# A graph attention and feed-forward kernel: fetched keys are added by VectorE instead of through TensorE and ScalarE

**Profile.** The page is one execution under the profiler, slowest core; times in us unless marked ns, Lnnn a source line. Parts: engine busy times, 40 slices in busy tenths (PEclk is TensorE's granted clock), DMA queues, the critical chain, the costliest instruction groups (busy, mean ns, idle before and its releaser), DMA issues. The chain is left out here.

```text
span 1452.1 us, 31310 instructions
## 1 busy us (share of the span) xinstructions
PE 1198.9 (83%) x8087; PEld 958.7 (66%) x8087; DVE 1071.1 (74%) x3296; ACT 666.9 (46%) x1720; POOL 811.5 (56%) x850
## 2 busy tenths in 40 slices
PE   5678787778878884489898989998999997489997
PEld 5566676566666663367676777776777775367776
DVE  9576667666766674358787878778787888779993
ACT  0222322223222321567677767677776772333332
POOL 0077777777777777677776767676666740000000
PEclk9955555665555555689999999999999999699999
DMA  9310111011101110777776777776767790510002
GB/s 208 103 36 29 35 35 35 29 35 35 34 29 35 35 34 31 205 220 215 207 215 182 213 189 205 192 210 191 206 186 208 188 144 1 154 35 11 0 0 89
DMA packets 149260, 161.37 MB, mean 111 GB/s; under 512 B 77542, under 2 KB 126262, under 8 KB 148934
## 3 DMA queue, kind: packets, MB, share of 16 engines
q0 software_dynamic: 40704, 98.60, 25.1%
q1 hardware_dynamic: 104590, 57.69, 14.5%
q10 hardware_dynamic: 3896, 4.37, 1.2%
HBM read 117.02 MB, written 23.43 MB: 97 GB/s over the span
## 5 line engine op out<-in xcount | busy, mean ns | idle before, releaser
L869 POOL DMA_INDIRECT kv<-kv_rows,rec x440 | 424.8, 965 | 180.2 <-issue 129.4
L441 POOL DMA_INDIRECT edge_records<-record,slot x392 | 383.5, 978 | 140.9 <-issue 131.6
L1143 PE MATMUL ps_z<-weighted,onehot 128*128 128x272 f32 x880 | 248.9, 407 | 31.4 <-DVE acc L1069 30.9
L1143 PEld LDWEIGHTS ps_z<-weighted,onehot 128*128 128x128 f32 x880 | 160.5, 193 | 61.6 <-DVE acc L1069 28.8
L633 PEld LDWEIGHTS ps_a<-running,low_rows 128*128 128x128 f32 x784 | 148.1, 286 | 32.9 <-issue 32.9
L633 PE MATMUL ps_a<-running,low_rows 128*128 128x25 f32 x784 | 146.5, 346 | 9.9 <-issue 9.8
L1069 DVE TENSOR_TENSOR acc<-acc,ps_z 128x272 f32 x220 | 94.7, 430 | 65.0 <-issue 37.5
L916 ACT ACTIVATE distance<-iota_row,rec 128x128 f32<-128x128 f32 x440 | 139.3, 390 | 0.3 <-DMA rec<-edge_records 0.3
L1076 DVE TENSOR_TENSOR weighted<-kv,ps_weights 128x1024 f32<-128x1024 f32 x110 | 133.4, 1212 | 3.3 <-ACT weights L922 3.3
L623 PE MATMUL ps_a<-ident_bf,low_b 128*128 128x128 bf16 x392 | 92.4, 288 | 35.8 <-DVE same_before L546 35.8
L1202 PE MATMUL ps_qk<-kv,ident 128*128 128x256 f32 x440 | 118.7, 394 | 3.3 <-DMA kv<-kv_rows,rec 3.3
(11 more groups left out here) (222 smaller groups left out, 2257.6 us busy)
## 6 DMA issues: line engine op xcount, KB each, us to landing
q_pair<-q_sb SPq DMA_DIRECT2D x220, 96.0 KB
rec<-edge_records SPq DMA_DIRECT2D x28, 480.0 KB, 6.1
kv<-kv_rows,rec POOLq DMA_INDIRECT x440
edge_records<-record,slot POOLq DMA_INDIRECT x392, 2.2
kv_rows<-kv_out SPq DMA_DIRECT2D x25, 192.0 KB
x_sb<-in_x_dram ACTq DMA_DIRECT2D x1, 3072.0 KB
attr_sb<-in_edge_attr_dram SPq DMA_DIRECT2D x1, 2646.0 KB
x_again<-in_x_dram SPq DMA_DIRECT2D x4, 640.0 KB, 4.4
```

The lines of the kernel that those rows point to most:

```text
L441: nc.gpsimd.indirect_dma_start(out=records, out_offset=bass.IndirectOffsetOnAxis(ap=slot[:, u, k:k + 1], axis=0), in_=record[:, u, k, :], ...
L869: nc.gpsimd.indirect_dma_start(out=kv[:, u, t, :], out_offset=None, in_=kv_rows, in_offset=bass.IndirectOffsetOnAxis(ap=rec[:, u, t, DST:D ...
L1143: last = nc.tensor.matmul(bank(pz, bz, k), onehot[:, pz, bz * BATCH + 2 * k + t], weighted[:, bz % 2, 2 * k + t].rearrange("p h d -> p (h ...
```

**Timings so far.**

| | before |
|---|---|
| median of three runs | 1464.4 us |
| profiled execution, its own time | 1453.85 us |
| profiled execution, span from first to last instruction | 1452.1 us |
| TensorE busy over the span | 1198.9 us (83%) |
| VectorE busy over the span | 1071.1 us (74%) |
| ScalarE busy over the span | 666.9 us (46%) |
| GpSimd busy over the span | 811.5 us (56%) |
| mean granted TensorE clock | 0.827 |

**Reference program.**

```python
qkv = x @ Wqkv + bqkv
q = qkv[:, :DH].reshape(n, H, D)
k = qkv[:, DH:2 * DH].reshape(n, H, D)
v = qkv[:, 2 * DH:].reshape(n, H, DIM // H)
s, t = (edge_index[0], edge_index[1])
qe = q[s] * SCALE
ke = k[t]
ke = ke + (edge_attr @ Wk_rpe + bk_rpe).reshape(e, H, D)
qe = qe + (edge_attr @ Wq_rpe + bq_rpe).reshape(e, H, D)
compat = jnp.einsum('ehd,ehd->eh', qe, ke)
attn = _segment_softmax(compat, s, n)
msg = (v[t] * attn[..., None]).reshape(e, DIM)
out = jax.ops.segment_sum(msg, s, num_segments=n)
```

**Patch.** VectorE now waits for the fetched keys of the batch, adds them to the attribute part in `P_qk` and writes the sum to `keys` in SBUF, waits for that, and multiplies as before. TensorE no longer multiplies the fetched keys with the identity, ScalarE no longer copies the keys out of PSUM, and the waits that belonged to both are gone. The semaphore `k_ready` is gone, and `keys_ready` is now counted by VectorE.

```diff
@@ -736,7 +736,6 @@
         attr_rows_ready = sem("attr_rows_ready")
         node_transposed = sem("node_transposed2")
         node_rows_ready = sem("node_rows_ready")
-        k_ready = sem("k_ready")
         q_ready = sem("q_ready2")
         keys_ready = sem("keys_ready")
         product_ready = sem("product_ready")
@@ -877,7 +876,6 @@
         def _(act):
             act.sem_inc(attr_rows_ready, 1)
             act.sem_inc(node_rows_ready, 2)
-            act.sem_inc(keys_ready, 1)
             act.sem_inc(src_wide_ready, 2)
             act.sem_inc(exp_ready, 1)
             act.sem_inc(den_ready, 1)
@@ -925,11 +923,6 @@
                     if not isinstance(A, int) or A > 1:
                         act.wait_ge(q_ready, A)
                     nc.scalar.activation(attr_rows[:, ba % 2], P_parts[:], ACT.Copy).then_inc(attr_rows_ready, 1)
-                if exists(B):
-                    act.wait_ge(k_ready, B + 1)
-                    if not isinstance(B, int) or B > 0:
-                        act.wait_ge(product_ready, B)
-                    nc.scalar.activation(keys[:, bb % 2].rearrange("p (t d) -> p t d", d=QK), side(1), ACT.Copy).then_inc(keys_ready, 1)
                 if exists(A):
                     act.wait_ge(distance_ready, A + 1)
                     nc.scalar.activation(onehot[:, pa, ba * BATCH:(ba + 1) * BATCH], distance[:], ACT.Relu, scale=-1.0, bias=ones[:, 0:1]).then_inc(onehot_ready, 1)
@@ -1085,8 +1078,11 @@
                 if b == 1 and maxima:
                     carries(m)
                 if exists(B):
-                    dve.wait_ge(keys_ready, B + 2)
+                    dve.wait_ge(kv_in[pg * NBATCH + bb], rg * 64 + 64)
                     dve.wait_ge(q_ready, B + 3)
+                    nc.vector.tensor_tensor(keys[:, bb % 2].rearrange("p (t d) -> p t d", d=QK), kv[:, pg, bb * BATCH:(bb + 1) * BATCH, 0:QK],
+                                            side(1), ALU.add).then_inc(keys_ready, 1)
+                    dve.wait_ge(keys_ready, B + 1)
                     dve.wait_ge(score_ready, B + (NBATCH + 1))
                     nc.vector.tensor_tensor(product[:].rearrange("p (t d) -> p t d", d=QK), keys[:, bb % 2].rearrange("p (t d) -> p t d", d=QK),
                                             side(0), ALU.mult).then_inc(product_ready, 1)
@@ -1192,16 +1188,10 @@
                 if exists(B):
                     if isinstance(B, int) and B == 0:
                         pe.wait_ge(weights_spread, 16 * PAIRS)
-                    pe.wait_ge(keys_ready, B + 1)
                     pe.wait_ge(product_ready, B + 1)
                     for k in range(BATCH):
                         nc.tensor.matmul(P_qk[:, k * 2 * QK:(k + 1) * 2 * QK], attr_rows[:, bb % 2, k * 128:(k + 1) * 128],
                                          wstack[:].rearrange("p s d -> p (s d)"), start=k % 2 == 0, stop=False, skip_group_check=True)
-                    pe.wait_ge(kv_in[pg * NBATCH + bb], rg * 64 + 64)
-                    for i in range(2):
-                        last = nc.tensor.matmul(side(1, slice(2 * i, 2 * i + 2)), ident[:], kv[:, pg, bb * BATCH + 2 * i:bb * BATCH + 2 * i + 2, 0:QK],
-                                                start=False, stop=False, skip_group_check=True)
-                    last.then_inc(k_ready, 1)
                 sums(range(1, 2))
                 if isinstance(n, int) and n == 0 and b == 2:
                     pe.wait_ge(ends_in, 16)
@@ -1209,7 +1199,6 @@
                 if exists(B):
                     pe.wait_ge(q_in[bb], g * 32 + 32)
                     pe.wait_ge(node_rows_ready, B + 3)
-                    pe.wait_ge(keys_ready, B + 2)
                     for k in range(BATCH):
                         q = q_pair[:, bb, k // 2]
                         for j in range(3):
```

**Outcome.** New time over old: 1.0373, so slower.

| | before | after |
|---|---|---|
| median | 1462.3 us (4 runs, 1455.29 to 1465.89) | 1516.3 us (4 runs, 1514.27 to 1516.84) |
| profiled execution, its own time | 1453.85 us | 1514.27 us |
| profiled execution, span | 1452.1 us | 1512.5 us |

The kernel became slower by 54 us: the ratio is 1.0373, 95% interval 1.033 to 1.0415. It lies in the attention stage: between the profiled spans, which are 60.4 us apart, the product of the last batch starts 58.6 us later (1206.1 us before, 1264.7 us after).

The account below looks back on a forecast made before the run. VectorE was to become the limit in the attention stage: 75 us addition plus 4 us wait less 51 us relief gives +28 us; +24 us was taken, so 1488 us, 8 times in 10 between 1458 and 1520 us.

Parts of the forecast that it names:

- VectorE's added work: Attention stage: one 128x512 float32 addition per batch with one operand from PSUM, 110 x 0.686 = 75 us.
- TensorE's relief: VectorE's waits given back: 40.3 us before the multiplication, 10.8 before the accumulation, 51 together; perhaps part of 15.7 before the carry scan.
- a fall of TensorE's clock: Attention stage: TensorE will pause in every batch; if its clock falls there, the stage becomes 50 us or more longer.
- the 37.5 us of "issue" ahead of the accumulation: VectorE's idle time before the accumulation in the attention stage, 37.5 us, claimed to stay after the change.
- the case for a faster kernel: The 37.5 us are slack behind TensorE and shrink: -10 or -25 us, about 1440 us; chance 0.15 for over 1% faster.
- The sum for VectorE: Attention stage: 75 + 4 - 51 = +28 us, about +12 if the carry scan's wait vanishes; +24 taken.
- The wait of the multiplication for the addition: VectorE, each batch: the multiplication waits for the addition just before it, about 4 us in all, priced from two dependent scans.

**Why the prediction was wrong.**

Foreseen was 1488 us, 24 us slower, because VectorE gains more work than it loses in waiting. Measured were 1516 us, 54 us slower. The main cause of the measured 54 us is in two parts of about equal size. One is the place of VectorE's loop code, which the prediction did not consider. The other is VectorE's added work less TensorE's relief, which it did. That 1516 us still lies within the foreseen 1458 to 1520 us is luck: the one reason that the prediction gave for a longer time was a fall of TensorE's clock, and that is not what made it.

- **The place of the code: 28 to 31 us.** The kernel after was 1516.3 us; with its attention loop moved 16 instructions later by fills that do nothing, it was 1462.8 us, 53.5 us less. The kernel before gained 24 us from a move by 32 instructions (1461 to 1436.7 us). So stops in fetching code cost 24 us before and 53.5 us after, 29.5 us more; from the other side, 54 us less the 26 us that the change costs without such stops (1436.7 to 1462.8 us) leaves 28 us. The change shifts the loop's head from VectorE instruction 390 to 406, because the steps unrolled ahead of the loop have grown too; 8 instructions behind the head the loop crosses into the next block of code, and the trace points to that block not being there yet. At each of the loop's 7 turns VectorE stands still twice, 4.0 to 4.8 us at the branch and 3.1 us on average just ahead of the addition; in the kernel before it is 3.8 to 4.5 us at the branch and 0.5 us a little later. The same shift of 16 instructions made in the kernel before, by fills alone, cost 31 us (1461 to 1492.2 us), and with the loop at that place the change costs 24 us more (1516.3 us).

- **The step that failed:** the 37.5 us of "issue" ahead of the accumulation (idle time in which VectorE waited for nothing that the profile shows) were taken as something that stays, and in the case for a faster kernel as slack that might shrink. They were neither: nearly all of them were code fetches at the loop's turn, whose length hangs on where the code lies. With the loop of the kernel before moved by 32 fills 0.4 us of them were left; in the kernel after they had grown to 34.5 us there and 22.0 us more ahead of the addition. That the group with "issue" was seen and given no cause is the mistake; a timeline of one turn, read with the instruction queue, would have named it.

- **The sum for VectorE: right in size.** VectorE's added work less the waits that it loses was foreseen as +28 us by the sum, +24 us as the likeliest. Between kernels without fetch stops the change costs 26 us in the medians and 33 us between the profiled spans (1424.0 and 1457.2 us; the profiled execution of the kernel before took 1425.8 us, 11 us below its median). The addition was priced at 686 ns and took 682.

- **Its terms less so.** The wait of the multiplication for the addition was put at 4 us and measured 12.3 us (0.11 us each; the scans from which it was taken show 0.04). The relief was put at 40.3 us ahead of the multiplication, 10.8 us ahead of the accumulation and perhaps 15.7 us ahead of the carry scan. Between the kernels without stops the first came to 30.7 us (40.6 to 9.9), the last was nearly whole (18.9 us to less than 2), and the second was nothing: the idle time ahead of the accumulation is 35.3 us before and 36.9 us after. That TensorE ended last there hid that VectorE could not have gone much sooner; at that place it also loads addresses of `acc` into registers, 0.34 us each in the trace and not counted as busy. This last reason was not tested. Addition 75, its wait 12, less 31 and 17 to 19, plus 2 for the accumulation, makes some 40 us of VectorE's time; the first and last product of the stage lie 36.2 us further apart (578.5 and 614.7 us), and 4.8 us of that come from an earlier start. A wait was put too low, the relief of the product and the accumulation too high, and that of the carry scan was left out of the sum of 28 us; that these came out near it together is partly luck.

- **TensorE's clock: it fell, but did not cost 50 us.** That it would fall in TensorE's pauses came true: the mean over 600 to 1200 us was 0.87 in the kernel after, where it was 0.98 before. The foreseen cost of 50 us or more, for which the prediction gave no sum, did not come. With the stops gone and TensorE still relieved the clock was 0.95, and the whole change cost 26 us. Of the 8 us by which a pass of the loop is longer in the kernel after than in the same kernel moved by 16 fills (76.3 and 68.3 us), 7.2 us lie across the turn, where VectorE stands still; that leaves 0.8 us for all other steps, the clock's share included. What a low clock costs in single steps was not isolated.

- **Relief and addition by themselves,** without fetch stops: relieving TensorE and ScalarE without adding on VectorE gained 29 us (1436.7 to 1407.9), adding on VectorE without relief cost 50 us (to 1486.8). The gain of 29 us is that of a kernel whose products also waited 20.9 us for fetched keys. So the exchange loses at both places of the code where it was measured, 26 us without stops and 24 us with them: an operation of 0.68 us on VectorE between the queries and the product costs more than 1.08 us of TensorE's time gives back.

The Trainium skill ("Runtime: NRT & Kernel Launch", section "Instruction fetch mechanics") states that a branch whose target is not among the code at hand forces a fetch before the engine goes on. This case's traces agree: 3.6 to 5.4 us from the branch to its target at each turn where the loop lay in four blocks, and 0.3 us where it lay in three. The same page of the Trainium skill puts an engine's instruction memory at 32 KiB for most engines, refilled in blocks of 16 KiB. The measurement differs and decides: VectorE's packets here are 8192 bytes, and a loop of up to 327 instructions ran from memory in three such blocks, but not in four. The traces do not tell what becomes of the fourth.

**What to carry to other kernels.**

Before a change to a looped kernel is judged by a few per cent, look at the turn of the loop on the busiest engine. A stop there that the profile calls "issue", with packets in the instruction queue, can hang on where the code lies, and then an edit in or ahead of the loop can change it; here such stops were worth 24 to 54 us. Compare the two versions with the loop at a place where neither fetches code, or at least at the same place in both (here 26 and 24 us); otherwise part of the verdict is on the placement. And an idle time put down to another engine is given back only down to what lies beneath it, which the name beside the idle time does not show (here 35.3 and 36.9 us ahead of the accumulation, before and after the change, without code stops).

**What was not expected of the hardware.**

- Sixteen one-column fills ahead of a loop changed the time of a kernel by +31 us (1461 to 1492.2 us) or by -53.5 us (1516.3 to 1462.8 us), depending on where the loop had lain.
- VectorE's loop of 310 or 327 instructions ran without one code packet when it touched three blocks of 128, and fetched 27 to 31 packets of 8192 bytes in 430 us when it touched four.
- At one turn of the kernel after it took 1.9 to 2.2 us from the start of a code packet to VectorE's next instruction (939.1 to 941.0, and 933.8 to 936.0 us). The first packet after the branch at 931.9 us started 1.9 us later.
- The idle time ahead of the same instruction was put down to TensorE in one kernel and to VectorE in another (16.9 and 15.6 us) and hardly changed in sum (35.3 and 36.9 us).
